# Audio tower on one core: router, expert-bias and state-spread products in rounded halves, with every engine's order written out by hand

## The chip, the core and the metric

One Trainium2 chip, one core. The metric is the device time in microseconds (us) of the slowest core, here the only one; lower is better. Engines are called as in the profile: PE (TensorE matmul), PEld (its weight load), DVE (VectorE), ACT (ScalarE), POOL (GpSimd), SP (SyncE, which issues nearly all DMAs).

## The reference, cut to what matters

```python
h = conv1d(x, w_eff)                      # 64 batches, 250 rows -> 235 rows, 64 channels, 16 taps
    # w_eff = cos(phases) * w_real - sin(phases) * w_imag
h = h + ssm(layernorm(h))                 # 2 layers on sequences of length 1:
    # xn = layernorm(x); xs, gate = split(xn @ in_w + in_b)
    # xc = silu(xs * tap + tap_b); B, C, dt = xc @ xproj_w
    # dt = softplus(dt @ dtproj_w + dtproj_b)
    # y  = (dt * sum_s(B * C) + D) * xc * silu(gate); x = y @ out_w + out_b + x
h = h + moe(layernorm(h))
    # logits = x @ gate_w + gate_b            (8 experts)
    # cw = softmax(logits), kept for the two largest, else 0
    # out = sum_e cw[e] * (gelu(x @ W1[e] + b1[e]) @ W2[e] + b2[e])
```

The sequence has length 1, so the state is dt times B times xc, and the sum over the states leaves one number, sum(B*C), for each token. That number has to be spread over the 128 inner channels: that is the "spread" below.

## The kernel before, in words

The 64 batches are worked in 16 chunks of 4 batches (`NCH`, `G`). A chunk has `W` = 472 columns, each with two tokens of 64 features on the 128 partitions. PE needs all of PSUM: bank 0 (`HEAD`) for the convolution and the first layer norm, banks 1 to 4 (`RING`) for the two layers, banks 5 and 6 (`HID`) for the router and the experts' hidden rows, bank 7 (`YB`) for the experts' sum.

A chunk passes these stages: transpose of x (`transpose_x`, L929), convolution in three products of rounded halves (`conv`, L939), layer norm (`center` L951, ACT's square L492, DVE's sum L690, POOL's power L435 and L440, DVE's scale L705, `turn` L960), layers 0 and 1 (`project_in` L974, `project_states` L982, `project_dt` L988, `spread_states` L994, `project_out` L1001 and L1006), a third layer norm, the router (`gate` L1017, then `gate_shift`, `gate_pick`, `gate_weigh` on DVE, L778 to L813), the turn of the expert weights into rows (`expert_weights` L1024, `weight_rows` L819), their way through DRAM so that they come back on all partitions (`cw_out` L363, `cw_in` L368), and 8 experts (`hidden` L1042, `gelu` L548 on ACT, `product` L824 on DVE, `expert_out` L1050), the sum with the residual (L831) and the turn back to tokens (`tokens` L1057, `to_tokens` L554).

Numbers are kept near float32 in two ways. Some products take float32 operands as they are. Others take an operand as a rounded high half (type fp32r, `ah`) and the rounded rest (`al`), in three products: high times high, low times high, high times low. In the parts that the change touches:

- `gate` makes for each of the 4 batches three products of 16 columns with `gwh` and `gwl`, the halves of the router's weights.
- `expert_bias` (L1031) is one float32 product of 16 rows, `b2z` by `cwT`, the rows of the expert weights; it opens the sum in bank 7.
- `bc_product` (L728) writes B times C in float32 (`bcp`), and `spread_states` multiplies it with a matrix of ones, one float32 product of 64 rows for each half of a chunk and each layer.

Every engine runs the function `step` of its own. In step t, chunk t is in the convolution, t-1 in layer 0, t-2 in layer 1, t-3 in the router and t-4 in the experts. The order within a step is written once for each engine and is the same in all steps, those at the ends included, where a stage without a chunk is just left out:

```python
        def run_steps(eng, step, depth):
            for t in range(depth + 1):
                step(*(t - k if t >= k else None for k in range(depth + 1)))
            with eng.Fori(1, NCH - depth) as i:
                step(*(i + depth - k for k in range(depth + 1)))
```

Engines meet through semaphores, and each works strictly in its order: what waits holds up all that stands behind it on that engine. Before step 0 comes the making of the tap weights: SP's loads, six small DVE operations on the angles, ACT's sine (L472), a DVE product with the cosine (L631), a POOL product with the sine (L429), their difference on DVE (L633) and 18 transposes on PE (L898). The layers' weights are folded on DVE (L642 to L658) and PE between the first convolution and the first `center`, and the experts' weights are split on DVE (L663 to L666) before the second layer norm of chunk 0.

## Time and profile before

| | |
|---|---|
| median of 3 runs | 780.44 us (779.22 to 780.69) |
| the profiled execution | 779.23 us |
| its span, first to last instruction | 777.4 us |
| mean granted PE clock | 0.968 of full speed |
| PE busy | 702.1 us, 90% |
| DVE busy | 579.6 us, 75% |
| ACT busy | 479.5 us, 62% |
| POOL busy | 214.2 us, 28% |
| share of the 16 DMA engines on the hardware queue | 32.0% |

Times in the profile are counted from the first instruction. A busy PE includes the time in which a matmul's columns run out of the array, so that neighbouring matmuls overlap: what one costs the engine is read from the start of one row to the start of the next. A float32 matmul leaves two records, so its counts are twice those of the program.

### The profile page before, as it was taken

Reading aid. Unit: us, or ns where it says so; the run is one execution under the profiler, and the core shown is the slowest. Engines: PE = TensorE matmul, PEld = TensorE weight load, DVE = VectorE, ACT = ScalarE, POOL = GpSimd, SP = SyncE. Lnnn points to the kernel's source line nnn. Section 1 sums busy time; section 2 is a strip of 40 time slices with the busy share of each in tenths; the row PEclk is TensorE's granted clock in tenths of the full one; section 3 lists DMA queues with packets and bytes.
Section 4 is the critical chain, followed back from the end, with each engine's and each line's share of the span. In section 5 each row is a group of like instructions: output and inputs, shape, how many; then the busy total and the mean of one; then the engine's idle time right before and its main releaser. Section 6 shows DMA issues by size and latency. Waiting matters only on the chain.

```text
span 777.4 us, 13476 instructions
## 1 busy us (share of the span) xinstructions
PE 702.1 (90%) x4017; PEld 412.5 (53%) x4017; DVE 579.6 (75%) x1134; ACT 479.5 (62%) x778; POOL 214.2 (28%) x167
## 2 busy tenths in 40 slices
PE   2685889999999999999999999999999999988866
PEld 1554455655655555655555555555555556454432
DVE  3234558889697887879797887878797887898644
ACT  2053547676667576667667666767667676776544
POOL 3113233324242331214242332313242322403100
PEclk9786989999999999999999999999999999999978
DMA  5000003325160705234160706143160706051633
GB/s 112 21 14 27 0 26 92 124 70 184 35 217 25 225 1 170 81 108 143 41 210 25 226 0 195 56 119 132 46 205 25 226 6 228 5 205 47 214 127 112
DMA packets 59520, 80.17 MB, mean 103 GB/s; under 512 B 5172, under 2 KB 59368, under 8 KB 59496
## 3 DMA queue, kind: packets, MB, share of 16 engines
q1 hardware_dynamic: 59496, 79.88, 32.0%
q8 instruction: 12, 0.20, 0.1%
q14 instruction: 12, 0.10, 0.0%
HBM read 67.80 MB, written 4.33 MB: 93 GB/s over the span
## 4 chain that ended last, share of the span: by engine, by line
PE 76%; issue 8%; DVE 7%; ACT 5%; POOL 3%; DMA 1%; ACTq 0%; SPq 0%; DVEq 0%; POOLq 0%
PE bank L1050 13%; PE bank L939 13%; PE bank L1042 12%; PE bank L974 6%; PE bank L988 6%; PE bank L982 6%; PE bank L951 5%; PE bank L1001 3%; ACT gl L548 2%; PE bank L1017 2%; POOL lnr L435 2%; PE bank L1031 2%; PE bank L960 2%; PE bank L1006 1%; DVE al L715 1%
## 5 line engine op out<-in xcount | busy, mean ns | idle before, releaser
L548 ACT ACTIVATE gl<-bank,vcol 128x472 f32<-128x472 f32 x256 | 154.9, 651 | 107.0 <-PE bank L1042 87.6
L824 DVE TENSOR_TENSOR gl<-gl,cwb 128x472 f32<-128x472 f32 x256 | 167.9, 684 | 18.6 <-DMA cwb<-cw_rows 12.6
L435 POOL TENSOR_TENSOR lnr<-lnve,nhalf 118x8 f32<-118x8 f32 x48 | 87.2, 1825 | 294.0 <-DVE lnve L699 244.4
L1050 PE MATMUL bank<-gl,w2s 128*64 128x472 f32 x512 | 126.2, 576 | 0.0
L445 POOL TENSOR_TENSOR u<-xc,u 128x472 f32<-128x472 f32 x64 | 74.3, 1189 | 185.7 <-ACT u L515 185.7
L1042 PE MATMUL bank<-ah,w1h 64*128 64x472 f32 x256 | 63.4, 491 | 21.9 <-ACT gl L548 18.9
L1042 PEld LDWEIGHTS bank<-ah,w1h 64*128 64x128 f32 x256 | 24.4, 187 | 84.4 <-ACT gl L548 63.8
L1050 PEld LDWEIGHTS bank<-gl,w2s 128*64 128x64 f32 x512 | 33.8, 136 | 58.6 <-issue 47.3
L515 ACT ACTIVATE u<-bank,bias_g 128x472 f32<-128x472 f32 x64 | 38.2, 651 | 34.4 <-PE bank L974 34.4
L744 DVE TENSOR_TENSOR dt<-bank,dt 128x472 f32<-128x472 f32 x64 | 40.0, 646 | 24.0 <-PE bank L994 21.9
L982 PE MATMUL bank<-xc,xpw 128*64 128x472 f32 x256 | 56.1, 560 | 0.9 <-ACT u L515 0.7
L988 PE MATMUL bank<-xc,wdt 128*128 128x472 f32 x128 | 55.8, 575 | 0.7 <-DVE bcp L728 0.7
L1042 PE MATMUL bank<-al,w1h 64*128 64x472 f32 x256 | 49.8, 382 | 0.0
L1042 PE MATMUL bank<-ah,w1l 64*128 64x472 f32 x256 | 49.7, 382 | 0.0
L526 ACT ACTIVATE ex<-bank,vcol 128x472 f32<-128x472 f32 x64 | 39.9, 648 | 13.7 <-PE bank L988 11.6
L738 DVE SCALAR_TENSOR_TENSOR dt<-bank,vcol,ex 128x472 f32<-128x472 f32 x64 | 42.2, 694 | 6.4 <-ACT ex L531 6.2
L509 ACT ACTIVATE xc<-bank,bias_x,vcol 128x472 f32<-128x472 f32 x64 | 44.0, 743 | 1.7 <-PE bank L974 1.0
L960 PE MATMUL bank<-ident,lna 118*128 118x118 f32 x192 | 29.7, 279 | 15.8 <-DVE lna L705 8.6
L750 DVE SCALAR_TENSOR_TENSOR dt<-dt,vcol,u 128x472 f32<-128x472 f32 x64 | 42.5, 704 | 0.1
L939 PE MATMUL bank<-xh,cwh 128*128 128x472 f32 x144 | 40.5, 432 | 1.4 <-DVE xl L678 1.4
L690 DVE TENSOR_REDUCE lnvar<-lnsq 118x8 f32<-118x512 f32 x48 | 32.6, 680 | 11.6 <-ACT lnsq L492 11.5
L548 ACT ACT_TABLE_LOAD x16 | 20.5, 1283 | 33.5 <-PE bank L1042 33.4
(137 smaller groups left out, 1312.5 us busy)
## 6 DMA issues: line engine op xcount, KB each, us to landing
cwb<-cw_rows SPq DMA_DIRECT2D x128, 472.0 KB, 7.7
xs<-in_x_dram SPq DMA_DIRECT2D x16, 250.0 KB
cfd<-cf SPq DMA_DIRECT2D x16, 236.0 KB, 2.2
h2d<-h SPq DMA_DIRECT2D x16, 236.0 KB, 2.3
out_dram<-acc SPq DMA_DIRECT2D x16, 234.0 KB
w1f<-in_L_ffn_W_dram SPq DMA_DIRECT2D x2, 256.0 KB
cw_rows<-cwT SPq DMA_DIRECT2D x16, 29.5 KB, 1.6
wr_s<-in_L_tok_w_real_dram SPq DMA_DIRECT2D x1, 256.0 KB, 4.2
```

The source lines that it names most:

```text
L435: pool.tensor_tensor(lnr[:, i, :], lnve[:, i, :], nhalf[:, :], ALU.pow).then_inc(ln_r[i], 1)
L445: pool.tensor_tensor(u0[l][:, half(h)], xc[l][:, half(h)], u0[l][:, half(h)], ALU.mult)\
L509: act.activation(xc[l][:, half(h)], RING[l][h][:, 0:W], ACT.Silu, bias=bias_x[:, l:l + 1], scale=tapw[:, l:l + 1]).then_inc(xc_ready[l], 1)
L548: act.activation(gl[e % NGL][:, half(h)], HID[h][:, 0:W], ACT.Gelu, bias=b1c[:, e:e + 1]).then_inc(gelu_done, 1)
L824: dve.tensor_tensor(gl[e % NGL][:, half(h)], gl[e % NGL][:, half(h)], cwb[:, e, h, :], ALU.mult)\
L939: mm = pe.matmul(HEAD[:, 0:W], w[:, j, :], v[:, :, j:j + U], start=(part == 0 and j == 0), stop=(part == 2 and j == JT - 1))
L960: mm = pe.transpose(lnbank(i)[:, cols(g)], lna[:, i, g * 128:(g + 1) * 128], ident[0:U, 0:U])
L974: mm = pe.matmul(RING[l][p][:, 0:W], w[rows(p), l, m * DI:(m + 1) * DI], v[l][rows(p), :], start=(n == 0), stop=(n == 2))
L982: mm = pe.matmul(RING[l][k][rows(h), 0:W], xpw[:, l, RK + k * DS:RK + (k + 1) * DS], xc[l][:, half(h)], start=True, stop=True)
L988: pe.matmul(RING[l][h][:, 0:W], wdt[:, l, :], xc[l][:, half(h)], start=True, stop=True)\
L1042: mm = pe.matmul(HID[p][:, 0:W], w[rows(p), e, :], v[2][rows(p), :], start=(n == 0), stop=(n == 2))
L1050: mm = pe.matmul(YB[rows(p), 0:W], w2s[:, e, :], gl[e % NGL][:, half(p)], start=False, stop=(e == E - 1))
```

## The change

It changes numbers' forms, orders, and the start.

1. **Router.** The weights' high and low halves stand side by side in one tile of 32 columns (`gwc`), beside a second tile with the high half and zeros (`gwz`); each batch takes two products of 32 columns in place of three of 16. DVE adds the two groups of 16 logits with one more operation.
2. **Expert bias.** `gate_weigh` writes the weights three more times: rounded twice, and the rest once. `expert_weights` turns 80 columns in place of 16. ACT copies 48 of the rows, rounded (`weight_halves`), and the bias is one rounded product of 48 rows.
3. **Spread.** ACT copies B times C rounded (`states_hi`), POOL subtracts (`states_lo`), and each spread is two rounded products of 64 rows.
4. **Start.** Both kinds of tap weights lie on 128 partitions, cosine and sine are one ACT operation, the product is one DVE operation in two parts, and 18 float32 products with a matrix of +1 and -1 (`fold`) subtract and transpose at once. The phases come over ACT's DMA queue. The second chunk's x is loaded ahead of the layers' weights.
5. **DRAM rows.** Each chunk has its own rows in DRAM, and each `cw_in` waits by itself for the products of the chunk before.
6. **Order.** All engines' orders are written out: chunks 0 and 1 ahead of a loop of six rounds, and what follows chunk 7 behind it. In the loop (`Fori(2, 8)`) each engine's order of the same stages differs from the one before; the places of which the prediction speaks are shown below the diff.

```diff
             def spread_states(l, h, c):
-                pe.wait_ge(bcp_ready[l], c + 1)
+                pe.wait_ge(bcl_ready[l], c + 1)
                 pe.wait_ge(dt_ready[l], 2 * c + h + 1)
-                pe.matmul(RING[l][h][:, 0:W], ones[rows(h), :], bcp[l][rows(h), :], start=True, stop=True)\
+                pe.matmul(RING[l][h][:, 0:W], onesr[rows(h), :], bch[l][rows(h), :], start=True, stop=False)
+                pe.matmul(RING[l][h][:, 0:W], onesr[rows(h), :], bcl[l][rows(h), :], start=False, stop=True)\
                     .then_inc(spread_done[l], 1)
...
                 for g in range(G):
-                    for n, (v, w) in enumerate(((ah, gwh), (ah, gwl), (al, gwh))):
-                        mm = pe.matmul(HID[0][0:U, g * EP:(g + 1) * EP], v[2][:, cols(g)],
-                                       w[:, :, :].rearrange("d p e -> d (p e)"), start=(n == 0), stop=(n == 2))
+                    for n, (v, w) in enumerate(((ah, gwc), (al, gwz))):
+                        mm = pe.matmul(HID[0][0:U, g * 2 * EP:(g + 1) * 2 * EP], v[2][:, cols(g)],
+                                       w[:, :, :, :].rearrange("d s p e -> d (s p e)"), start=(n == 0), stop=(n == 1))
...
             def expert_bias(c):
-                pe.wait_ge(cwT_ready, c + 1)
+                pe.wait_ge(cwH_ready, c + 1)
                 reuse(pe, acc_ready, c)
-                pe.matmul(YB[:, 0:W], b2z[:, :, :].rearrange("k p d -> k (p d)"), cwT[:, :], start=True, stop=False)\
-                    .then_inc(b2_done, 1)
+                pe.matmul(YB[:, 0:W], b2r[:, :], cwH[:, :], start=True, stop=False).then_inc(b2_done, 1)
...
+            def weight_halves(c):
+                act.wait_ge(cwT_done, c + 1)
+                reuse(act, b2_done, c)
+                act.copy(cwH[:, :], HID[1][0:3 * EP, 0:W]).then_inc(cwH_ready, 1)
+
+            def states_hi(l, c):
+                act.wait_ge(bcp_ready[l], c + 1)
+                reuse(act, spread_done[l], 2 * c)
+                act.copy(bch[l][:, :], bcp[l][:, :]).then_inc(bch_ready[l], 1)
...
+            def states_lo(l, c):
+                pool.wait_ge(bch_ready[l], c + 1)
+                reuse(pool, spread_done[l], 2 * c)
+                pool.tensor_tensor(bcl[l][:, :], bcp[l][:, :], bch[l][:, :].bitcast(F32), ALU.subtract)\
+                    .then_inc(bcl_ready[l], 1)
...
-                dve.tensor_tensor(cwt[:, :, :], lpw[:, :, :], lsel[:, :, :], ALU.mult).then_inc(cw_ready, 1)
+                weight = lpw[:, :, :].rearrange("u (g n) e -> u g (n e)", n=2)
+                picked = lsel[:, :, :].rearrange("u (g n) e -> u g (n e)", n=2)
+                dve.tensor_tensor(cwq[:, :, 4, :], weight, picked, ALU.mult).then_inc(cw_part, 1)
+                dve.tensor_tensor(cwq[:, :, 0, :].bitcast(F32R), weight, picked, ALU.mult).then_inc(cw_part, 1)
+                dve.tensor_tensor(cwq[:, :, 2, :].bitcast(F32R), weight, picked, ALU.mult).then_inc(cw_part, 1)
+                dve.wait_ge(cw_part, 3 * c + 3)
+                dve.tensor_tensor(cwq[:, :, 1, :].bitcast(F32R), cwq[:, :, 4, :], cwq[:, :, 0, :], ALU.subtract)\
+                    .then_inc(cw_ready, 1)
...
             def cw_in(e, c):
+                landed, free = held(16 * (c + 1)), held(2 * E * c - 2 * (E - 1 - e))
                 if e == 0:
-                    sp.wait_ge(cw_rows_in, 16 * (c + 1))
-                sp.dma_start(cwb[:, e, :, :], cw_rows[e].broadcast_to([128, 2, W])).then_inc(cwb_in[e], 16)
+                    sp.wait_ge(cw_rows_in, landed)
+                if not first(c):
+                    sp.wait_ge(prod_ready, free)
+                sp.dma_start(cwb[:, e, :, :], cw_rows[e, bass.ds(c, 1)].rearrange("c p w -> c p w").broadcast_to([128, 2, W]))\
+                    .then_inc(cwb_in[e], 16)
```

**PE, where a round of the loop ends and the next begins.** Before (banks 1 to 4 are the ring of the two layers; the branch is the loop's end; what comes next is the product of expert 1, the center of the first norm, the bias):

```order
L988 MATMUL bank<-xc,wdt 128x472 x4
L939 MATMUL bank<-xh,cwl 128x472 x9
L1024 MATMUL bank<-ident,cwt 16x118 x4
L1057 MATMUL bank<-ident,yh 118x128 x4
L939 MATMUL bank<-xl,cwh 128x472 x9
L1042 MATMUL bank<-ah,w1h 128x472 x2
L1042 MATMUL bank<-ah,w1l 128x472 x2
L1042 MATMUL bank<-al,w1h 128x472 x2
L994 MATMUL bank<-bcp,ones 128x472 x4
L294 REGISTER_ALU
L294 COMPARE_AND_BRANCH
```

Now, the end of a round (`expert_out` of expert 7, two time products, tokens, a time product, the expert weights' turn, a time product, the first third of the convolution):

```order
L2381 MATMUL bank<-gl,w2s 64x472
L2315 MATMUL bank<-xc,wdt 128x472 x2
L2388 MATMUL bank<-ident,yh 118x128 x4
L2315 MATMUL bank<-xc,wdt 128x472
L2355 MATMUL bank<-ident,cwq 80x118 x4
L2315 MATMUL bank<-xc,wdt 128x472
L2267 MATMUL bank<-xh,cwh 128x472 x9
```

and, in the round's beginning, from the low half of the first spread through expert 0 to the last third of the convolution and expert 1 (ahead of it stand `expert_bias`, the second third of the convolution and the high half of that spread):

```order
L2322 MATMUL bank<-bcl,onesr 128x472
L2373 MATMUL bank<-ah,w1h 128x472 x2
L2373 MATMUL bank<-ah,w1l 128x472 x2
L2373 MATMUL bank<-al,w1h 128x472 x2
L2320 REGISTER_ALU
L2321 MATMUL bank<-bch,onesr 128x472
L2322 MATMUL bank<-bcl,onesr 128x472
L2320 ISA
L2321 MATMUL bank<-bch,onesr 128x472
L2322 MATMUL bank<-bcl,onesr 128x472
L2267 MATMUL bank<-xl,cwh 128x472 x9
L2370 ISA
```

Between expert 0 and expert 1 there stood four spreads; now there stand two spreads and nine products of the convolution. The bias moved from behind expert 1's center to the round's first place, and behind the expert weights' turn only a time product and the first third of the convolution come ahead of it.

**ACT, at the beginning of a round of the loop, now** (lines 790 and 795 are softplus' exponential and logarithm, 810 is `states_hi`):

```order
L805 CAST cwH<-bank 48x472
L1003 ACT_TABLE_LOAD
L788 ISA
L790 ACTIVATE ex<-bank,vcol 128x472
L794 REGISTER_ALU
L795 ACTIVATE ex<-ex 128x472
L808 REGISTER_ALU
L810 CAST bch<-bcp 128x472
```

Before, one load of this table a step stood ahead of the router's exponential, and all of softplus followed it; now that load is still there at the round's end, and this is a second one in the round.

## Rows read from the trace of the kernel before

**Rows 1.** The page: busy time, share of the span and count of each engine

```profile
PE 702.1 (90%) x4017; PEld 412.5 (53%) x4017; DVE 579.6 (75%) x1134; ACT 479.5 (62%) x778; POOL 214.2 (28%) x167
```

**Rows 2.** Windows; columns: length, busy (count) of PE, PEld, DVE, ACT, POOL; clock, DMA

```profile
0.00:129.67 129.67, 89.30 (x436) 60.44 (x436) 58.62 (x121) 53.21 (x83) 34.68 (x44) 0.87 0.12 31
129.67:650.28 520.61, 506.52 (x2992) 299.07 (x2990) 429.22 (x831) 350.79 (x576) 157.11 (x108) 1.00 0.35 113
650.28:777.40 127.12, 106.25 (x594) 53.03 (x594) 91.77 (x184) 75.50 (x121) 22.41 (x15) 0.94 0.40 137
368.00:411.50 43.50, 42.25 (x250) 24.91 (x250) 35.70 (x70) 29.27 (x48) 13.10 (x9) 1.00 0.35 112
```

**Rows 3.** Waits of PE in the twelve steps: us, times, longest

```profile
PE bank L1042 <- ACT gl L548: 10.5, 11, 1.0
PE bank L974 <- DVE al L715: 3.6, 12, 0.3
```

**Rows 4.** Timeline of PE in one step: start, us, line, count

```profile
413.49 0.17 PE L1017 MATMUL bank<-gwh,ah 128*118 128x16 f32 x1
...
414.73 0.48 PE L974 MATMUL bank<-ah,inh 64*128 64x472 f32 x2
...
424.01 2.49 PE L939 MATMUL bank<-xh,cwl 128*128 128x472 f32 x9
426.34 0.57 PE L1024 MATMUL bank<-ident,cwt 118*16 118x118 f32 x4
...
430.00 1.85 PE L994 MATMUL bank<-bcp,ones 64*128 64x472 f32 x8
432.80 0.48 PE L1042 MATMUL bank<-ah,w1h 64*128 64x472 f32 x2 [0.95 <-ACT gl L548]
...
434.71 1.05 PE L1031 MATMUL bank<-cwT,b2z 16*128 16x472 f32 x2
435.70 0.48 PE L1042 MATMUL bank<-ah,w1h 64*128 64x472 f32 x2
```

**Rows 5.** Timeline of DVE: router and expert weights in the same step

```profile
414.83 0.23 DVE L778 TENSOR_TENSOR lgt<-bank,gbr 118x64 f32<-118x64 f32 x1 [3.02 <-PE bank L1017]
...
417.77 1.11 DVE L797 TENSOR_TENSOR lcd<-leq,rank 118x64 f32<-118x64 f32 x1
...
423.50 0.22 DVE L813 TENSOR_TENSOR cwt<-lpw,lsel 118x64 f32<-118x64 f32 x1
```

**Rows 6.** Timeline of POOL in the same step

```profile
416.46 4.64 POOL L445 TENSOR_TENSOR u<-xc,u 128x472 f32<-128x472 f32 x4 [11.27 <-ACT u L515]
```

**Rows 7.** Timeline of ACT: a table's load and what follows it

```profile
409.45 1.28 ACT L509 ACT_TABLE_LOAD   x1
410.75 2.80 ACT L509 ACTIVATE xc<-bank,bias_x,vcol 128x472 f32<-128x472 f32 x4
```

**Rows 8.** Groups by line: ACT's rounding copies and exponentials, POOL's products

```profile
L502 ACT CAST ah<-bank 128x472 fp32r<-128x472 f32 x48 | 26.7, 555 | 21.1 <-PE bank L960 17.0 <-PE bank L1042 2.9
...
L526 ACT ACTIVATE ex<-bank,vcol 128x472 f32<-128x472 f32 x64 | 39.9, 648 | 13.7 <-PE bank L988 11.6
...
L445 POOL TENSOR_TENSOR u<-xc,u 128x472 f32<-128x472 f32 x64 | 74.3, 1189 | 185.7 <-ACT u L515 185.7
...
L429 POOL TENSOR_TENSOR wk<-wi_s,cs 64x1024 f32<-64x1024 f32 x1 | 3.9, 3918 | 5.4 <-ACT cs L472 5.4
```

**Rows 9.** Timeline of PE from the first instruction to layer 1 of chunk 0

```profile
13.99 2.15 PE L898 MATMUL bank<-ident,wk 64*128 64x64 f32 x18 [13.99 <-DVE wk L633]
...
18.54 3.91 PE L939 MATMUL bank<-xh,cwh 128*128 128x472 f32 x9 [1.38 <-DVE xl L678]
...
38.55 1.02 PE L960 MATMUL bank<-ident,lna 118*128 118x118 f32 x4 [5.85 <-DVE hn L721]
...
41.98 0.76 PE L974 MATMUL bank<-ah,inh 64*128 64x472 f32 x2
...
69.58 1.05 PE L960 MATMUL bank<-ident,lna 118*128 118x118 f32 x4 [5.22 <-DVE lna L705]
```

More of the change, by code:

```diff
@@ L138, in audio_tower @@
         bcp = [sb(f"bcp{i}", [2 * DS, W]) for i in range(2)]
+        bch = [sb(f"bch{i}", [2 * DS, W], F32R) for i in range(2)]
+        bcl = [sb(f"bcl{i}", [2 * DS, W], F32R) for i in range(2)]
+        onesr = sb("onesr", [128, DI], F32R)
         lgt = sb("lgt", [U, NB, E])
@@ L174, in audio_tower @@
         s_pz = sem("pool_consts")
+        s_fold = sem("fold_ready")
         cmat_ready = sem("cmat_ready")
@@ new lines, in _ @@
+            load_taps()
+            load(0)
+            load(1)
+            load_layers()
+            load_experts()
+            keep_c(0)
+            load(2)
+            load(3)
+            keep_c(1)
+            keep_c(2)
+            load(4)
+            cw_out(0)
+            keep_h2(0)
+            cw_in(0, 0)
+            cw_in(1, 0)
+            cw_in(2, 0)
+            cw_in(3, 0)
+            cw_in(4, 0)
+            cw_in(5, 0)
+            cw_in(6, 0)
+            cw_in(7, 0)
@@ new lines, in _ @@
+            cw_in(2, 8)
+            cw_in(3, 8)
+            cw_in(4, 8)
+            cw_in(5, 8)
+            cw_in(6, 8)
+            cw_in(7, 8)
+            cw_out(9)
+            keep_c(11)
+            cw_in(0, 9)
+            cw_in(1, 9)
+            cw_in(2, 9)
+            load(13)
+            cw_in(3, 9)
+            keep_h2(9)
+            cw_in(4, 9)
+            cw_in(5, 9)
+            cw_in(6, 9)
+            store(8)
+            cw_in(7, 9)
+            cw_out(10)
+            keep_c(12)
@@ new lines, in _ @@
+            tokens(9)
+            center(0, 13)
+            hidden(2, 10)
+            project_out(0, 12)
+            spread_states(1, 1, 11)
+            hidden(3, 10)
+            center(1, 12)
+            expert_bias(10)
+            hidden(4, 10)
+            expert_out(0, 10)
+            project_out(1, 11)
+            expert_out(1, 10)
+            hidden(5, 10)
+            center(2, 11)
+            turn(0, 13)
+            hidden(6, 10)
+            expert_out(2, 10)
+            expert_out(3, 10)
```

2290 lines of the change are left out of this document (2007 added, 283 removed).

## The prediction

> **What bounds the kernel now.** I read first the busy times [rows 1]: PE is busy for 702.1 of 777.4 us, DVE, the next, for 579.6. The reader is to see that nothing else comes near PE, and that 75.3 us are lost on it somewhere. The windows say where [rows 2]. I cut at expert 1 of chunk 0 (129.67) and at expert 1 of chunk 12 (650.28), between which lie twelve steps with all stages in them. They take 520.6 us, 43.38 each (43.5 in the loop), and PE idles for 14.1 us in them. Before them PE idles for 40.4 us of 129.7 and its granted clock is 0.87; behind them it idles for 20.9 of 127.1, at 0.94. So there are three terms: front, twelve steps, end. In the twelve steps PE waits only for ACT's gelu ahead of expert 1 (10.5 us in 11 times) and for the low half of a turned norm (3.6 us in 12) [rows 3]. A step is PE's work plus 1.25 us of waiting, so what takes work off PE shortens each step, as long as nobody else is late.
>
> **One step, part by part.** Costs are from start to next start in PE's timeline [rows 4].
>
> - *Bias.* The float32 product at 434.71 holds PE until 435.70: 0.99 us. A rounded product of 472 columns costs a ninth of the convolution's third, 2.33 / 9 = 0.26 (24.01 to 26.34). I take 0.25, saved 0.74. Bounds: 0.5 saved (should the new row also wait a little for its copy) and 0.79.
> - *Router.* Twelve products from 413.49 to 414.73: 1.24 us, 0.103 each. Eight at the same pitch are 0.83: saved 0.41. A pitch for 32 columns stands in no row; the lower bound is that it grows with the columns by half (8 x 0.155 = 1.24, nothing saved), the upper 0.41. I take the upper, since 16 columns are so few that the weights' load must set the pitch.
> - *Spread.* Four products of 64 rows begin at 430.00, the last record ends at 431.85, so they hold PE for about 1.7 us, 0.42 each. Now there are eight rounded ones. At 0.2 each (a pass of half the array cannot cost more than the 0.26 of a full one) they are 1.6, at 0.26 they are 2.1. I take no change, bounds 0.2 saved and 0.4 lost.
> - *The wait of 0.95 us* ahead of expert 1 [rows 3, 4]. ACT must load a table and run two gelus between expert 0 and expert 1, 1.28 and twice some 0.6, 2.5 us [rows 7, 8]. Before, only 1.7 us of spreads stood between. Now two spreads (0.8) and the last third of the convolution (2.1 to 2.3) do: the wait goes, 0.95 saved. The 0.3 us for the norm's low half stays.
> - *New on ACT*: one copy of the weights and two of B times C at 0.555 [rows 8], and a second table load at 1.28: 2.95 us a step on an engine busy 29.3 of 43.5 [rows 2]. Hidden by ACT's idle time unless a chain runs over it. There is one: the expert weights' turn, copy 0.55, load 1.28, exponential 0.65, logarithm taken as long, 0.65, copy of B times C 0.55, POOL's subtraction 1.19 [rows 7, 8], with some 0.1 for each of six handovers, 5.5 us. In that time PE runs a time product (taken at 0.73), the convolution's first third (2.1 to 2.3), the bias (0.25) and its second third (2.33), 5.4 to 5.6 us, before it asks for the spread. It fits with nothing to spare; I price it at 0 and keep +0.5 for the range.
> - *New on POOL*: two subtractions at 1.19, 2.4 us on an engine busy 13.1 of 43.5 [rows 2, 8]: free as time.
> - *New on DVE*: one operation more in the router, three more for the weights, 0.23 each and some 0.02 between: 1.0 us on 35.7 [rows 2, 5]. This is on a chain. From the logits at 414.83 DVE needed until 423.72, 8.9 us, and PE came for the result at 426.34, with 2.6 to spare. In the new order a third of the convolution (2.33) and a time product (0.73) have moved behind the turn, and one pair of expert products (0.84) and the tokens (0.4) ahead of it: 0.8 left, less the 1.0 of new operations. So PE is 0.2 us late; should DVE still have products of the experts to finish when the logits come, up to 1.3. I take 0.3.
> - *SP*: each of the eight `cw_in` waits for products of the chunk before, long made at that place of its queue. Separate rows in DRAM take away a reuse of the same rows. Priced 0.
>
> A step: 43.49 - 0.74 - 0.41 - 0.95 + 0.3 = 41.7 us. Twelve of them against 520.6: **-20.2 us**. Bounds 41.0 and 42.8.
>
> **The front** [rows 9]. PE started at 13.99, after DVE, POOL and DVE had taken turns on the taps; these turns (POOL's product of 3.9 us [rows 8] and the difference after it) go. The 18 products are now float32 with 128 rows, dearer (0.25 to 0.5 each against 0.12). The convolution started at 18.54 and should start at about 15. From there to `turn` of chunk 0 at 38.55 lay folding of weights between convolution and `center`; it now stands behind `center`, beside ACT's and POOL's work on the norm: 4 to 5 us. Layer 0 should start at 33 in place of 41.98. Then DVE's split of the experts' weights, which held back the turn at 69.58 (5.22 us), is moved into gaps: 3 to 4 us more. The second chunk's x now blocks SP until PE has turned the first, near 8.5 us, and 17 loads of the layers' weights queue behind it; they are wanted at 22 and I price it at 0. Sum 9 + 4 = **-13 us**, bounds -8 and -17.
>
> **The end** [rows 2]. The four steps of the end have ever fewer stages. 1.15 us of PE's work goes for each of the chunks 12 to 15, 4.6; of the 20.9 idle I give the written-out order 3, and take back 0.6 for the longer router chain of the last chunk, where nothing else is left to run. **-7 us**, bounds -3 and -11.
>
> Sum -40.2: a span of 737.2. The profiled execution took 1.8 us more than its span and the median of the runs 1.2 more than the profiled one: **740 us**.
>
> **A rule weighed: the shared port.** In the step shown, POOL's products run from 416.46 to 421.10, and DVE's operation at 417.77, the same form as the one of 0.23 at 414.83, took 1.11 [rows 5, 6]. So a DVE operation on two SBUF operands stands still while POOL reads SBUF. The Trainium skill (SBUF — State Buffer, "Who interferes with whom") says that such a DVE instruction and a GpSimd one exclude each other for the whole instruction; by that rule, the trace agrees. It speaks against the change, which puts 32 subtractions more on POOL. In my order they fall where DVE reads PSUM, and cost nothing; if they do not, that is the second and third rival.
>
> **The rivals.**
> 1. *Only PE counts* (0.22). No lateness at the turn, the norm's 0.3 goes too: a step of 41.0, front -16, end -11. 520.6 - 492 = 28.6, with 27: 725 us. For it: PE at 97% in the twelve steps. Against: the 0.8 us spare at DVE's chain is used up.
> 2. *DVE is late at each turn* (0.17). Half of the seven weight operations fall under POOL's products and take 0.5 more on average, a subtraction meets a product: 1.3 more, a step of 43.0. 4.6 + 20 saved: 756 us.
> 3. *DVE becomes the bound, slower than before* (0.05). Both subtractions block DVE for all their length (2 x 1.19) and four two-input operations of the weights stand under POOL at 1.1 in place of 0.23 (3.5): 5.9 us on the cycle router, weights, turn, a step of 47.6. 12 x 4.2 = 50 lost, 20 gained at the ends: 811 us. It turns the sign from 3.4 us more a step on, 45.05.
> 4. *ACT's table loads cost more than their row* (0.05). Were ACT to stand still after each load as long again, the chain to the first spread would be 1.2 us too long in each step: 754 us. Against: the product after the load at 409.45 starts at 410.75, 1.30 later [rows 7]. The Trainium skill (ScalarE: Activation LUTs, "What ACT_TABLE_LOAD costs") adds a drain of 1.38 us to each switch; no row of this trace shows it behind a load.
> 5. *The router's products save nothing* (0.06): eight at 0.155, +0.41 for 16 chunks: 747 us.
>
> **How the numbers follow.** The forecast has what is left, 0.45, with its own range 730 to 750. 722 to 762 holds it, the first, second, fourth and fifth rival and the bounds of the terms. A change of less than 0.2% (1.6 us) cannot be told from none here; that would take a step 1.7 us longer than forecast and no gain at the ends, or one 3.4 us longer with it, little room: same 0.02. Slower has the third rival and a stall I haven't seen: 0.06. Faster 0.92.
>
> **What would show it.** In the windows of the changed kernel a step of 41.7; expert 1 without a wait for gelu; a wait for the expert weights (`cwq`) of some tenths; the bias at 0.25, the router at 0.83, eight spreads at 1.6; layer 0 of chunk 0 at 33. I am wrong in the mechanism if PE waits for `bcl` or `cwq` by over 1 us a step, or if most of the gain lies at the ends.

## The result, and the profile after

The change made the kernel slower: 790.64 us (785.63 to 793.48) against 780.28 beside it, a ratio of 1.0141 [1.0121, 1.0162]. Forecast was 740. The rows below are of the fastest of its four executions (785.63), so they show 6.4 us lost where the medians have 10.4.

The page of the changed kernel, its busy line, and the windows of the prediction's cut (expert 1 of chunk 0 at 128.18, of chunk 12 at 643.52), with one round of the loop as the last. They answer to [rows 1, 2]:

```profile
PE 705.9 (90%) x3955; PEld 409.1 (52%) x3955; DVE 596.8 (76%) x1205; ACT 515.4 (66%) x835; POOL 253.8 (32%) x202
```

```profile
0.00:128.18 128.18, 96.11 (x444) 64.64 (x445) 64.62 (x134) 54.88 (x87) 37.74 (x52) 0.85 0.15 41
128.18:643.52 515.34, 499.35 (x2931) 292.77 (x2930) 438.18 (x878) 380.59 (x621) 187.65 (x132) 0.99 0.37 113
643.52:783.80 140.28, 110.40 (x583) 51.74 (x582) 94.03 (x195) 79.92 (x127) 28.42 (x18) 0.91 0.39 123
362.40:403.80 41.40, 41.10 (x247) 24.20 (x246) 36.34 (x74) 31.90 (x53) 15.70 (x11) 1.00 0.40 118
```

The reader is to see that a round of the loop takes 41.40 us, better than the forecast 41.7, and that none of the three terms came out: the front gains 1.5 us for 13, the twelve steps 5.3 for 20.2 (twelve rounds at 41.4 would be 496.8, so the steps outside the loop are 18.5 too long), and the end loses 13.2 where 7 were to be gained. Of the 18.5 us, 12.4 are PE's idle time (16.0 in the twelve steps, where twelve rounds would have 3.6). In the end PE idles 29.9 us for 20.9 [rows 2], at a clock of 0.91 for 0.94. PE's waits over the whole span, the first six:

```profile
PE bank L2355 <- DVE cwq L1618: 13.4, 5, 4.2
PE bank L2257 <- DMA xs<-in_x_dram: 8.5, 1, 8.5
PE bank L2286 <- DVE lna L1501: 7.5, 3, 4.2
PE bank L2301 <- DVE al L1511: 7.0, 6, 1.5
PE bank L2373 <- ACT gl L822: 5.8, 9, 1.3
PE bank L2321 <- DVE dt L1534: 5.6, 5, 3.4
```

In place of gelu's 10.5 us in 11 times [rows 3] the expert weights (`cwq`) are waited for 13.4 us, in five places only, two of them of over 4 us. Where the time went is seen best by the start of the router's first product of each chunk:

| chunk | 0 | 1 | 2 | 3 | 8 | 9 | 10 | 12 | 13 | 14 | 15 | end |
|---|---|---|---|---|---|---|---|---|---|---|---|---|
| before | 113.1 | 153.7 | 196.0 | 239.5 | 457.0 | 500.5 | 544.0 | 631.0 | 672.1 | 708.7 | 739.8 | 777.4 |
| after | 103.5 | 149.8 | 193.8 | 238.3 | 446.0 | 494.2 | 538.7 | 622.3 | 662.1 | 708.4 | 744.0 | 783.8 |

Ahead by 9.6 us at chunk 0, by 1.2 at chunk 3, by 11.0 at chunk 8 (the loop's work), by 5.3 at chunk 10, by 0.3 at chunk 14, behind by 6.4 at the end. The long steps are 46.3 (chunk 0 to 1), 48.2 (8 to 9), 46.3 (13 to 14).

Chunk 8 to 9 shows what they have in common. DVE, POOL and PE of the changed kernel, the stretch from 454 to 461 (start, us):

```profile
455.36 0.20 DVE L1606 RECIPROCAL lrc<-lsm 118x8 f32<-118x8 f32 x1
455.60 1.16 DVE L1608 TENSOR_TENSOR lpw<-lex,lrc 118x64 f32<-118x64 f32 x1
456.79 1.11 DVE L1614 TENSOR_TENSOR cwq<-lpw,lsel 118x64 f32<-118x64 f32 x1
457.82 1.22 DVE L1615 TENSOR_TENSOR cwq<-lpw,lsel 118x64 fp32r<-118x64 f32 x1
458.96 1.21 DVE L1616 TENSOR_TENSOR cwq<-lpw,lsel 118x64 fp32r<-118x64 f32 x1
460.21 0.22 DVE L1618 TENSOR_TENSOR cwq<-cwq 118x64 fp32r<-118x64 f32 x1
```

```profile
455.50 1.18 POOL L593 TENSOR_TENSOR bcl<-bcp,bch 128x472 fp32r<-128x472 f32 x1 [14.47 <-ACT bch L810]
456.64 3.46 POOL L587 TENSOR_TENSOR u<-xc,u 128x472 f32<-128x472 f32 x3
```

```profile
460.49 0.81 PE L2355 MATMUL bank<-ident,cwq 118*80 118x118 f32 x3 [2.97 <-DVE cwq L1618]
```

POOL stood idle for 14.47 us, since the subtraction of B times C stands ahead of the gated products in its written order and waits for ACT's rounding; ACT's four gates (the gated products' inputs) had been ready between 450.2 and 452.0. Once it is let go, this subtraction and the three products behind it run back to back exactly under DVE's operations on the weights, and four of these take 1.11 to 1.22 us for 0.22. In the loop the gated products stand first: in the round above the five operations on the weights take 0.22 to 0.23 each (from 372.48), and PE doesn't wait. Already at 413.40, where POOL's first subtraction behind its loop (`states_lo(1, 8)`, at 413.30) stands ahead of a gated product, two of the five are hit (1.16 and 1.11) and PE waits 0.97. Behind the wait of 2.97 comes the lower clock level, 1.2 GHz for 2.4. Windows of the changed kernel around it, and at chunk 0, where four operations and the last are hit and PE waits 4.19 us:

```profile
453.00:459.80 6.80, 4.51 (x18) 1.73 (x14) 6.41 (x9) 4.62 (x8) 4.30 (x4) 1.00 0.00 1
459.80:466.60 6.80, 6.11 (x16) 4.64 (x17) 4.23 (x10) 4.03 (x7) 1.87 (x3) 0.50 0.00 0
118.50:121.90 3.40, 2.95 (x10) 2.65 (x11) 2.52 (x7) 2.02 (x4) 0.23 (x1) 0.50 0.04 9
```

In the step from chunk 13 to 14 the same kind of burst meets other operations of DVE: POOL idles for 4.33 us ahead of a subtraction, and of what DVE does under it and the four operations behind it, two clamps of the softplus take 2.68 us together from 682.24 (0.40 each elsewhere). There it is `dt` that is late:

```profile
677.53 1.18 POOL L593 TENSOR_TENSOR bcl<-bcp,bch 128x472 fp32r<-128x472 f32 x1 [4.33 <-ACT bch L810]
686.25 0.73 PE L2321 MATMUL bank<-bch,onesr 64*128 64x472 f32 x1 [3.38 <-DVE dt L1534]
```

### The profile page after: what moved, and what is told of

Same layout as the page of the kernel before. It is cut to its first block, busy times and chain, and to the rows that moved or that the text cites. A ratio compares the mean times of both kernels' runs of the same rounds, so it can differ in the third digit from the quotient of the medians.

```text
span 783.8 us, 13196 instructions
## 1 busy us (share of the span) xinstructions
PE 705.9 (90%) x3955; PEld 409.1 (52%) x3955; DVE 596.8 (76%) x1205; ACT 515.4 (66%) x835; POOL 253.8 (32%) x202
## 3 DMA queue, kind: packets, MB, share of 16 engines
HBM read 67.81 MB, written 4.33 MB: 92 GB/s over the span
## 4 chain that ended last, share of the span: by engine, by line
PE 38%; issue 31%; POOL 13%; DVE 9%; DMA 3%; ACT 3%; SPq 1%; POOLq 1%; DVEq 0%; ACTq 0%
PE bank L2381 8%; PE bank L2301 6%; PE bank L2373 5%; POOL lnr L577 5%; POOL u L587 4%; PE bank L2267 3%; PE bank L2309 3%; PE bank L2277 2%; PE bank L2286 2%; DMA cwb<-cw_rows 2%; POOL hc L600 2%; PE bank L2346 2%; POOL bcl L593 2%; PE bank L2329 1%; PE bank L2257 1%
## 5 line engine op out<-in xcount | busy, mean ns | idle before, releaser
L1629 DVE TENSOR_TENSOR gl<-gl,cwb 128x472 f32<-128x472 f32 x256 | 163.0, 670 | 27.8 <-DMA cwb<-cw_rows 14.6
L577 POOL TENSOR_TENSOR lnr<-lnve,nhalf 118x8 f32<-118x8 f32 x48 | 84.8, 1776 | 107.3 <-DVE lnve L1489 69.8
L587 POOL TENSOR_TENSOR u<-xc,u 128x472 f32<-128x472 f32 x64 | 79.3, 1257 | 118.1 <-ACT u L779 118.1
L593 POOL TENSOR_TENSOR bcl<-bcp,bch 128x472 fp32r<-128x472 f32 x32 | 39.5, 1246 | 128.6 <-ACT bch L810 128.6
L2373 PE MATMUL bank<-ah,w1h 64*128 64x472 f32 x256 | 69.2, 472 | 7.8 <-ACT gl L822 5.8
L582 POOL TENSOR_TENSOR lnr<-lnve,nhalf 118x8 f32<-118x8 f32 x16 | 29.1, 1820 | 132.2 <-DVE lnve L1495 132.2
L2315 PE MATMUL bank<-xc,wdt 128*128 128x472 f32 x128 | 61.9, 603 | 0.1
L2373 PE MATMUL bank<-al,w1h 64*128 64x472 f32 x256 | 55.8, 377 | 0.0
L2373 PE MATMUL bank<-ah,w1l 64*128 64x472 f32 x256 | 55.7, 376 | 0.0
L1540 DVE TENSOR_TENSOR dt<-bank,dt 128x472 f32<-128x472 f32 x64 | 40.0, 641 | 16.6 <-PE bank L2322 16.6
L790 ACT ACTIVATE ex<-bank,vcol 128x472 f32<-128x472 f32 x64 | 40.7, 654 | 17.7 <-PE bank L2315 17.3
L795 ACT ACTIVATE ex<-ex 128x472 f32<-128x472 f32 x64 | 36.8, 594 | 23.1 <-DVE ex L1528 22.9
L1528 DVE TENSOR_SCALAR ex<-ex 128x472 f32<-128x472 f32 x64 | 40.5, 643 | 14.6 <-ACT ex L790 14.5
L773 ACT ACTIVATE xc<-bank,bias_x,vcol 128x472 f32<-128x472 f32 x64 | 42.9, 743 | 5.3 <-PE bank L2301 5.2
```

What stands on the lines that cost most here:

```text
L577: pool.tensor_tensor(lnr[:, i, :], lnve[:, i, :], nhalf[:, :], ALU.pow).then_inc(ln_r[i], 1)
L587: pool.tensor_tensor(u0[l][:, half(h)], xc[l][:, half(h)], u0[l][:, half(h)], ALU.mult)\
L593: pool.tensor_tensor(bcl[l][:, :], bcp[l][:, :], bch[l][:, :].bitcast(F32), ALU.subtract)\
L1629: dve.tensor_tensor(gl[e % NGL][:, half(h)], gl[e % NGL][:, half(h)], cwb[:, e, h, :], ALU.mult)\
L2315: pe.matmul(RING[l][h][:, 0:W], wdt[:, l, :], xc[l][:, half(h)], start=True, stop=True)\
L2373: mm = pe.matmul(HID[p][:, 0:W], w[rows(p), e, :], v[2][rows(p), :], start=(n == 0), stop=(n == 2))
```

## The experiments

Ratios are to the kernel before, run on the same chip; "step" is from router to router in the loop.

| run | what | median us | ratio | step |
|---|---|---|---|---|
| (after) | the change | 790.6 | 1.0141 [1.0121, 1.0162] | 41.4 |
| pool_order | POOL's order at the ends | 774.0 | 0.9936 [0.9915, 0.9958] | 41.4 |
| loop_tail | loop's order behind the loop | 772.9 | 0.9911 [0.9894, 0.9927] | 41.4 |
| loop_all | and ahead of it | 771.9 | 0.9903 [0.9886, 0.9919] | 41.4 |
| unrolled | loop_tail without a loop | 775.4 | 0.9956 [0.9934, 0.9978] | 41.3 |
| no_halves | loop_tail, float32 spread | 774.2 | 0.9936 [0.9902, 0.9970] | 42.0 |
| old_router_bias | loop_tail, router and bias as before | 784.4 | 1.0075 [1.0051, 1.0099] | 42.0 |
| weight_copies | after, two copies for two products | 790.9 | 1.0147 [1.0110, 1.0184] | 41.4 |
| old_order_parts | old order, router and bias | 812.8 | 1.0446 [1.0427, 1.0466] | 45.1, 45.6 |
| old_order_all | and the halves | 843.0 | 1.0814 [1.0774, 1.0855] | 47.1, 48.5 |
| old_order_parts_2 | with the combined table | 768.0 | 0.9861 [0.9844, 0.9878] | 42.9 |
| old_order_all_2 | with it | 778.8 | 1.0000 [0.9983, 1.0016] | 43.2, 44.2 |
| end_mended | two mends on loop_tail | 764.8 | 0.9822 [0.9803, 0.9841] | 41.4 |
| filled_wait | idle products in a wait | 775.1 | 0.9956 [0.9941, 0.9970] | 41.4 |
| mended_2 | end_mended, copies, last chunks | 766.0 | 0.9826 [0.9797, 0.9854] | 41.4 |
| mended_filled | and idle products at the start | 762.9 | 0.9803 [0.9758, 0.9848] | 41.4 |

The theory is that the arithmetic and the loop gain, and that the written-out ends lose it, above all by POOL's order. Rivals: the arithmetic's new work on ACT and POOL, the length of the straight code, the loop's order.

**pool_order.** One rule in POOL's written parts, at all places where the two meet:

```diff
-            states_lo(1, 9)
             gated(1, 0, 9)
             gated(0, 0, 10)
             gated(0, 1, 10)
-            states_lo(0, 10)
             gated(1, 1, 9)
+            states_lo(1, 9)
+            states_lo(0, 10)
```

> The changed kernel with POOL's order alone changed in the written-out parts: each subtraction of the rounded B times C stands behind the gated products next to it, as in the loop. Theory (the subtraction ahead of the gated products holds POOL idle until ACT's rounding is there, and then puts four POOL products under DVE's weight operations, 1.10 to 1.22 each for 0.21 to 0.23): PE's waits for the weights at 114.8 (4.19), 162.8 (1.17) and 457.5 (2.97) shrink to 1 or less, and the half clock behind them (118.5 to 121.9, 459.8 to 466.6) goes: 7 us of waiting and 3 to 5 us of half clock, 780 (775 to 785). Rival A (these waits are only taken over by the next late thing): 788 to 792. Rival C (the later subtraction makes the spread late): slower than the changed kernel.

It gave 16.6 us between the medians, more than expected: 774.0 (the profiled executions, the fastest of each, are 13.0 apart). The same places of this kernel, DVE and then POOL:

```profile
448.69 0.22 DVE L1608 TENSOR_TENSOR lpw<-lex,lrc 118x64 f32<-118x64 f32 x1
448.95 1.09 DVE L1614 TENSOR_TENSOR cwq<-lpw,lsel 118x64 f32<-118x64 f32 x1
449.97 0.21 DVE L1615 TENSOR_TENSOR cwq<-lpw,lsel 118x64 fp32r<-118x64 f32 x1
450.11 0.21 DVE L1616 TENSOR_TENSOR cwq<-lpw,lsel 118x64 fp32r<-118x64 f32 x1
```

```profile
445.29 3.48 POOL L587 TENSOR_TENSOR u<-xc,u 128x472 f32<-128x472 f32 x3
448.73 1.24 POOL L593 TENSOR_TENSOR bcl<-bcp,bch 128x472 fp32r<-128x472 f32 x1
```

One operation is hit, not four. Of the 64 operations that write `cwq`, 10 took over 0.7 us in the changed kernel and 5 here; the wait of 4.19 is 1.17 and that of 2.97 is gone; two others stay as they were, 1.17 at chunk 1 and 4.14 at the last chunk. The time with half the clock fell from some 72 to some 51 us (sums over windows of 3 us). Nothing but the place of POOL's subtractions differs, so this is shown: their place in the written ends, with what follows from it, cost the change 16 of its 790 us, and turned its sign.

It is not all that the written-out orders cost. Between the routers of chunks 0 and 12 lie 517.9 us in the kernel before, 518.8 in the change and 511.6 here, where twelve rounds of the loop would have 496.8. The step from chunk 8 to 9 is still 46.8: the wait for the weights is gone, and one for `h` has come behind it, with 3.4 us at the lower clock after it:

```profile
474.41 0.78 PE L2277 MATMUL bank<-cmat,h 128*118 128x128 f32 x2 [2.22 <-DVE h L1554]
```

**loop_tail, loop_all, unrolled.** The loop runs to i = 10, the rest is its body with the missing stages left out; loop_all does so in front too; unrolled is loop_tail without a loop.

```diff
-            with pe.Fori(2, 8) as i:
+            with pe.Fori(2, 11) as i:
...
-            conv(1, 11)
-            spread_states(0, 0, 10)
...
+            expert_bias(11)
+            conv(1, 14)
+            spread_states(0, 0, 13)
```

> The changed kernel, its loop run to i = 10 and all that comes behind it (i = 11 to 15) in the loop's own order, with the stages of chunks past 15 left out. Theory (the loss lies in the orders written out behind the loop): the router of chunk 8 is at 446.0 as after; from there each step is 41.4, so chunk 12 is at 611.6 where the changed kernel has 622.3 and the kernel before 631.0; the end behind it takes the 146.4 us of the kernel before less 2.1 for each of about three steps, 140: span 752, time 755 (750 to 762), so faster than both. Rival A (the arithmetic itself, ACT's and POOL's new work, costs as soon as stages are missing): the end is no shorter than the changed kernel's 161.5 from chunk 12, span 773. Rival B (the written order is good and the loop's order is worse there): 785 or more.

> As loop_tail, and the part ahead of the loop too in the loop's order (i = -4 to 1 with the missing stages left out, the one-time weight work kept ahead of the stage that it stood before). Theory: the written front is 9.6 us ahead of the kernel before at the router of chunk 0 and only 1.2 at that of chunk 3, with steps of 46.3, 44.0 and 44.5; in the loop's order chunk 0 is later by up to 5, and the steps are 42 to 43: 4 us less than loop_tail (0 to 8), 751. Rival (the front's order is good, and its steps are long by the half clock and the start's waits): 0 to 10 more than loop_tail.

> The same order of every engine's work as loop_tail, with no loop at all: the nine rounds are written out as straight code too. Theory (the order of the work, not the length of the code, cost the changed kernel its time): within 2 us of loop_tail's 772.9, steps of 41.4. Rival (fetching straight code holds the engines up: the changed kernel has eight written-out steps behind its loop): each of the nine steps longer than 41.4 by 0.5 or more, 777 or above.

Up to chunk 12 loop_tail did as expected and a little better (608.8), its steps from chunk 3 to 12 all 41.3 or 41.4, but its end took 162.9 us, as rival A said, and not 140: 772.9. loop_all's front is 8 us later at chunk 0 (111.1) and at chunk 3 only 1.3 earlier (234.9 against 236.2): the same time. Unrolled has steps of 41.3, so the straight code doesn't hold up the steps. As a whole it is a little slower than loop_tail, by 0.45% (the two intervals do not overlap), more than the theory's 2 us; its 1.8 us of span over loop_tail are less than what one step, from chunk 0 to 1, has more (46.7 for 44.5, where the lower clock fell otherwise). The long end of loop_tail starts with a wait of 3.61 us. PE, ACT and POOL of loop_tail there:

```profile
661.95 0.60 PE L1984 MATMUL bank<-ident,cwq 118*80 118x118 f32 x4
662.39 0.96 PE L1944 MATMUL bank<-xc,wdt 128*128 128x472 f32 x2
663.28 0.48 PE L1991 MATMUL bank<-cwH,b2r 48*128 48x472 f32 x1
667.37 0.76 PE L1950 MATMUL bank<-bch,onesr 64*128 64x472 f32 x1 [3.61 <-POOL bcl L554]
```

```profile
662.59 0.55 ACT L733 CAST cwH<-bank 48x472 fp32r<-48x472 f32 x1
663.15 1.28 ACT L1080 ACT_TABLE_LOAD   x1
664.45 0.65 ACT L718 ACTIVATE ex<-bank,vcol 128x472 f32<-128x472 f32 x1
665.00 0.59 ACT L723 ACTIVATE ex<-ex 128x472 f32<-128x472 f32 x1
665.48 0.57 ACT L738 CAST bch<-bcp 128x472 fp32r<-128x472 f32 x1
```

```profile
666.13 2.51 POOL L554 TENSOR_TENSOR bcl<-bcp,bch 128x472 fp32r<-128x472 f32 x2 [6.26 <-ACT bch L738]
```

This is the prediction's chain of 5.5 us from the turn of the weights to the first spread, 5.0 here (662.39 to 667.37). In the loop the convolution's thirds lie over it; behind chunk 15's convolution only a time product and the bias do, 1.4 us.

**no_halves, old_router_bias.** Two parts of the arithmetic undone on loop_tail.

```diff
-    pe.matmul(RING[l][h][:, 0:W], onesr[rows(h), :], bch[l][rows(h), :], start=True, stop=False)
-    pe.matmul(RING[l][h][:, 0:W], onesr[rows(h), :], bcl[l][rows(h), :], start=False, stop=True)
+    pe.matmul(RING[l][h][:, 0:W], ones[rows(h), :], bcp[l][rows(h), :], start=True, stop=True)
```

```diff
-    pe.matmul(YB[:, 0:W], b2r[:, :], cwH[:, :], start=True, stop=False)
+    pe.matmul(YB[:, 0:W], b2z[0:EP, :, :].rearrange("k p d -> k (p d)"), cwT[:, :], start=True, stop=False)
...
```

> As loop_tail, but the spread of B times C again one float32 product of the unrounded values for each half (no rounding on ACT, no subtraction on POOL, no rounded halves). Theory 1 (the rounded halves are neither gain nor loss as PE's time, which is what the prediction said; they take 1.1 us of ACT and 2.4 us of POOL each step off the engines' slack only): the same as loop_tail within 3 us. Theory 2 (eight products hold PE for longer than four: busy 2.60 a step for 1.85): steps shorter by 0.3 to 0.75, 5 to 10 us less. Theory 3 (halves gain on PE, since the two row halves run side by side): 3 to 8 us more.

> As loop_tail, but with the router in twelve products of 16 columns and the expert bias one float32 product from the unrounded weights (and ACT's copy of their rounded part gone). Theory (these two parts are the gain that the prediction said: 0.41 and 0.74 a step): a step of 42.3 to 42.6 in the loop for 41.4, 785 to 790 in all. Rival (PE's rows of them are shorter, but something else sets the step): within 5 us of loop_tail.

The halves gain 0.6 us a step, which none of the prediction's terms had: PE needs 2.02 us for three spreads and expert 0's rows side by side (377.73 to 379.75), and 2.42 with float32 spreads (373.92 to 376.34); that is 0.40 of it, the rest was not taken apart. But the time is the same within the spread of no_halves' seven runs (768.8 to 777.8, its trace is of the fastest): without them the steps from chunk 13 on are 40.0 and 37.3 in place of 44.1 and 38.5, and the front is shorter. So they earn in the loop about what they cost at the ends. Router and bias together are worth 0.64 a step, not 1.15: the bias holds PE for 0.41 (335.67 to 336.08) against 0.98, the router for 0.91 against 1.32; these make 0.98, and where the other 0.34 went is open.

**weight_copies.** On the changed kernel, to see what stands still under POOL:

```diff
-    dve.tensor_tensor(cwq[:, :, 0, :].bitcast(F32R), weight, picked, ALU.mult)
+    dve.tensor_copy(cwq[:, :, 0, :].bitcast(F32R), cwq[:, :, 4, :])
...
```

> The changed kernel, every order as in it; of the four weight operations of DVE the second and third no longer multiply two arrays of SBUF but copy the first's result. Theory (an operation of DVE with two SBUF inputs stands still for the rest of a POOL product, and one with a single input does not): the two copies take 0.2 each at the routers of chunks 0 and 8 where they took 1.21 and 1.21 under POOL's products, so PE's waits for the weights there fall from 4.19 and 2.97 to about 2 and 1; the time falls by 3 to 8 us, 783 to 788. Rival (DVE is slow there for another reason, and copies are as slow): the copies take 1 us and more, time within 2 us of the changed kernel's 790.

The theory fell here. DVE and POOL of this kernel:

```profile
115.18 1.15 DVE L1608 TENSOR_TENSOR lpw<-lex,lrc 118x64 f32<-118x64 f32 x1
116.36 1.10 DVE L1614 TENSOR_TENSOR cwq<-lpw,lsel 118x64 f32<-118x64 f32 x1
117.50 1.07 DVE L1616 CAST cwq<-cwq 118x64 fp32r<-118x64 f32 x1
118.49 1.22 DVE L1617 CAST cwq<-cwq 118x64 fp32r<-118x64 f32 x1
```

```profile
115.06 2.32 POOL L593 TENSOR_TENSOR bcl<-bcp,bch 128x472 fp32r<-128x472 f32 x2 [4.73 <-ACT bch L810]
117.34 3.45 POOL L587 TENSOR_TENSOR u<-xc,u 128x472 f32<-128x472 f32 x3
```

A rounding copy with one SBUF input takes 1.07 and 1.22 under POOL's products and subtractions, 0.19 elsewhere; the softplus clamp, an operation with a scalar, 1.1 on average and up to 1.41 for 0.40. Of this kernel's DVE operations that begin under a POOL operation, those that read PSUM (0.64 to 0.71 either way), the reductions and the reciprocal (0.20 to 0.22, the long one 0.68) and the operations on 8 columns (0.17) are not held. The Trainium skill (SBUF — State Buffer, "Who interferes with whom") says that copies, casts and operations with a scalar can take the port shared with GpSimd too, and that a reduction on trn2 can't; by that rule, the trace agrees. PE's waits of 4.19 and 2.94 stayed, and the time.

**old_order_parts, old_order_all**, and again as **_2.** The order of the kernel before on all engines, with the new parts put in at one place each:

```diff
                 softplus_exp(0, 1, i + 3)
+                states_hi(1, i + 2)
+                states_hi(0, i + 3)
...
+                weight_halves(i + 1)
                 gelu(0, 0, i + 1)
```

The two `states_hi`, and POOL's `states_lo` behind its four gated products, are in old_order_all alone. Both have the change's new start and its rows in DRAM.

> The router's eight products and the rounded bias product (with ACT's copy of the weights ahead of the first gelu), and the changed kernel's one-time weight work, all in the order of the kernel before on every engine, its loop and its ends; the spread stays one float32 product of unrounded values. Theory (in the loop these two parts gave 0.64 a step, and the end of the kernel before, 146 us from the router of chunk 12, is the better one): a step of 42.7 to 43.0 for 43.5 and an end of 143 to 146; 766 to 771. Rival (ACT's copy ahead of gelu makes the wait for gelu in the old order longer by as much as PE saves): the step stays at 43.3 to 43.6, 775 or more.

> As old_order_parts, with the spread's rounded halves too: ACT's two copies behind the second exponential, POOL's two subtractions behind the gated products. Theory (the halves give 0.63 a step on PE where their chain is covered; in the old order the whole convolution lies ahead of the spread, so it is): 42.0 to 42.4 a step, 757 to 763. Rival (the new work on ACT ahead of the logarithms makes dt or the low halves late, and PE waits in each step): 43 or more a step, no faster than old_order_parts.

Both lacked the line that loads exponential and logarithm as one table, so ACT changed tables at each turn from one to the other; their times tell of that and not of the arithmetic. With that line:

> Old_order_parts with the line that it lacked and the kernel before has: the table for exponential and logarithm together, loaded ahead of each step's exponentials (without it ACT loaded five tables of 1.28 us a step for two). Three loads fewer are 3.8 us of ACT, so the 2.2 us wait for the weights' copy ahead of expert 0 goes. Theory as for old_order_parts: 42.7 to 43.0 a step, 766 to 771 in all. Rival (ACT's copy makes the wait for gelu, 0.95 a step in the old order, longer): 43.3 to 43.6 a step, 775 or more.

> Old_order_all with the same line. Theory as there (the halves give 0.63 a step where their chain is covered): 42.0 to 42.4 a step, 757 to 763. Rival (ACT's two more copies ahead of the logarithms make the spread or the gelu late): no faster than old_order_parts_2.

As expected, router, bias and the new start alone gain, with no engine's order touched: 768.0 us. The router of chunk 0 is at 103.6 for 113.1 and the lead stays (186.0 for 196.0 at chunk 2); steps are 42.9. The end is 150.5 us for 146.4, though, in the same order: PE waits 2.93 us at 670.12 for ACT's copy of the weights, and at the last chunk 3.91 for the weights themselves, where the kernel before waited 3.12. The halves on top, whose theory said 757 to 763, gain nothing here: 778.8, as PE's waits in the loop (330 to 470) say, of old_order_parts_2 and then of old_order_all_2:

```profile
PE bank L1741 <- ACT gl L707: 3.8, 4, 1.0
```

```profile
PE bank L1764 <- ACT gl L717: 6.0, 4, 1.5
PE bank L1764 <- ACT cwH L700: 1.0, 4, 0.3
```

Gelu is 1.5 us late for 1.0, the weights' copy 0.3, and six of the rounds have 3.4 us at the lower clock, 44.2 us for 43.2. The halves pay in the new order's loop alone.

**end_mended, mended_2.** The first mends the two things found, POOL's order in front and the chain at the end; the second adds the copies and moves the last chunk's expert products.

```diff
-            states_lo(0, 15)
...
-            states_hi(0, 15)
...
+                    pe.matmul(RING[l][h][:, 0:W], ones[rows(h), :], bcp[l][rows(h), :], start=True, stop=True)
```

> Loop_tail with two edits: POOL's subtractions behind the gated products ahead of the loop (as in pool_order), and the spread of B times C as one float32 product of unrounded values where the convolution no longer lies between (layer 0 of chunk 15, layer 1 of chunks 14 and 15), with no rounding and no subtraction there. Theory (the chain ACT copy, POOL subtraction has no cover once the convolution's thirds are gone; the 3.6 us wait for the low halves at 663.8 and the half clock behind it cost the end 5 us; POOL's order costs the front 3): the router of chunk 2 at 188.7, of chunk 12 at 603, the end 158: 763 (759 to 767). Rival (another wait takes its place in the end, the expert weights or the norm): the end stays at 162, 768 or more.

> End_mended with the two copies of weight_copies, and with the last chunk's first two expert products (and ACT's activations of them) put ahead of the last but one chunk's turn to tokens, where end_mended's PE waits 3.04 us for the sum (at 728.99). Theory: the wait for the weights at the router of chunk 0 (1.8) and the one for the sum shrink by 1 and 2 to 3 us, and less half clock follows: 761 (758 to 764). Rival (the last chunk is set by ACT's activations, which the turn now holds up): as end_mended, 765.

end_mended is 764.8 us, 1.8% faster than the kernel before: chunk 2 at 188.9, chunk 12 at 605.6, chunk 13 to 14 in 40.3 us for 44.1, all near what was expected. It has both mends at once; against loop_tail the first shows at chunk 2 (188.9 for 191.7), the second in the end's length (159.2 for 162.9). mended_2 missed its 761 and is no better.

**filled_wait, mended_filled.** Products of constants in place of idling, which change no result:

```diff
+            fill(16)
             spread_states(0, 0, 15)
```

> Loop_tail with 16 idle products (128 rows, 472 columns of constants, into a bank that nothing reads any more) on PE ahead of the first spread of chunk 15, where loop_tail's PE waits 3.6 us at 663.8 and then has the half clock from 667 to 679. They take the place of the wait and no other work. Theory (the waits cost twice, by themselves and by the half clock that comes behind them): the clock stays at its full level until past 700 and the step from the router of chunk 13 to that of chunk 14 falls from 44.1 to 39 to 41; 768 in all (766 to 770). Rival (the half clock there is not PE's idling but something else, or the stretch is not bound by PE): step and time as loop_tail, within 1.5 us.

> Mended_2 with 16 idle products of 472 columns on PE ahead of layer 0's turn of chunk 0, and 12 ahead of layer 1's, where PE waits 4.20 and 3.18 us and then has the half clock for 15 and 11 us. Theory (the half clock at the start comes of PE's idling and costs time): the clock stays whole past 45 or at least falls later, 2 to 6 us less than mended_2. Rival (the start is a chain through ACT and DVE, which PE's clock hardly shortens): within 1.5 us of mended_2.

filled_wait missed: the step from chunk 13 is 41.8 for 44.1, but unrolled, of the same order, has 42.6 there without it, and the whole is 775.1, no better than loop_tail's 772.9. The clock, before the wait, behind it and after:

```profile
652.50:667.00 14.50, 13.94 (x69) 6.28 (x68) 12.88 (x32) 12.45 (x20) 5.78 (x5) 1.00 0.05 19
667.00:673.00 6.00, 5.42 (x27) 3.93 (x25) 4.98 (x8) 5.36 (x10) 2.53 (x2) 1.00 0.67 177
673.00:679.00 6.00, 4.52 (x20) 2.30 (x22) 6.00 (x11) 2.96 (x6) 0.00 (x0) 0.72 1.05 378
```

It stays whole for 6 us more and falls behind the next waits. At the start the same did more. The stretch 30 to 45 of mended_2, then of mended_filled:

```profile
30.00:45.00 15.00, 10.32 (x33) 4.91 (x33) 4.61 (x12) 7.07 (x10) 3.65 (x3) 0.54 0.06 18
```

```profile
30.00:45.00 15.00, 11.98 (x55) 7.74 (x55) 6.00 (x16) 8.98 (x13) 5.32 (x5) 0.95 0.06 17
```

Chunk 0's router is 5.4 us earlier (97.2 for 102.6). Of the whole time 3.1 us are left, and the two intervals overlap, so this gain is likely and not shown.

## Why the prediction was wrong

- **The failed step: the written-out orders were priced as if they were as good as the loop's.** Forecast were -20.2 for the twelve steps, -13 for the front and -7 for the end; the profiled execution has -5.3, -1.5 and +13.2. The misses are 14.9, 11.5 and 20.2 us.
- **The step in the loop was right**, 41.4 for 41.7, but its terms less so: router and bias 0.64 for 1.15, the spread +0.6 saved for "no change", gelu's wait gone as said, the weights not late at all for 0.3. "Free as time" for POOL and "hidden" for ACT's 2.95 us held there: PE has no wait in a round.
- **"Twelve of them against 520.6".** The change has six rounds in a loop; the other steps of the twelve are written out, each engine in an order of its own, and I priced them as rounds. The order listings were there to read: POOL's shows `states_lo(1, 9)` ahead of three gated products. The steps outside the loop are 18.5 us too long. POOL's order is a part of this: by pool_order 7 us between the routers of chunks 0 and 12. The rest goes with the other engines' orders: with the loop's order behind the loop the same stretch is 505.6 us, with it in front too (loop_all) 496.0, twelve rounds and no more, though there chunk 0 comes 8 us later.
- **The front, "-13"**: the convolution at 16.91 (forecast 15), layer 0 at 34.35 (forecast 33) and the router of chunk 0 9.6 us early, so the mechanism and most of the size were right, and old_order_parts_2 keeps that gain. In the change the step to chunk 1 gives back 5.6 us of it (46.3 for 40.7), 3.3 of these by POOL's order (43.0 in pool_order), and the next two steps 2.7 more.
- **The end, "-7", was of the wrong sign.** "Of the 20.9 idle I give the written-out order 3" rested on no row. The end lost 13.2. I had worked out the chain that shows it, "it fits with nothing to spare", and didn't ask what covers it where the convolution is missing. The new work costs there in the old order too: 150.5 us from the router of chunk 12 with router and bias, 153.1 with the halves, for 146.4 before.
- **The port rule was weighed and judged wrongly**: "in my order they fall where DVE reads PSUM". In a round they fall on the softplus clamps (1.36 for 0.40 at 378.51), which costs PE nothing; in the written-out parts they and the products behind them fall on the weights' operations. The third rival's mechanism (four of these at 1.1 for 0.23) is what happened, at 3.8 us for its 3.5 (4.70 for 0.88 at chunk 8). I placed it in every step; it comes in full at two chunks, 0 and 8, and the sign turned by what these and the ends cost together. The fourth rival's price for a table load isn't seen: in loop_tail the activation behind the load at 663.15 starts at 664.45, 1.30 later. The fifth is out too, the router saves its 0.41 of PE. The bias holds PE for 0.41, not 0.25.
- **My own mark for a wrong mechanism**, waits for `cwq` by over 1 us a step, was not reached: 13.4 us in all. It was a mark for the mean of steps, and the loss was in single ones.

What stays open is the end: from the router of chunk 12 it takes 146.4 us before, and 157.5 to 163.5 in every version of the new order, with the loop's or the written end (161.5 in the change). old_order_all_2, which has all of the change's arithmetic, takes 153.1, so the new work accounts for some 7 of the 15 us and the order for the other 8. (The new order also has a little more of PE's work behind that router, 689 of its instructions for 671.) The chain above and the clock are parts of it; the rest wasn't taken apart.

## What to carry to other kernels

A pipeline's ends are not shorter rounds: for each chain that a full round hides, ask which stage covers it, and what the order does where that stage is missing. In a hand-written order, an operation that waits for a late input must not stand ahead of work that is ready, least of all on an engine whose burst then holds up another. Try new arithmetic in the old order first: here router, bias and the new start were worth 1.4% in it, and everything at once lost 1.4%.

## What the runs showed of the hardware that I had not expected

- Casts and wide operations with a scalar, SBUF to SBUF, stand still under POOL's products and subtractions as two-input ones do (1.07 and 1.22 us for 0.19; 1.1 for 0.40).
- Products on different halves of PE's rows run side by side: spreads and hidden rows of the changed kernel start 0.13 to 0.18 us apart and take 0.37 to 0.48 each. PE's timeline there:

```profile
338.37 0.48 PE L2321 MATMUL bank<-bch,onesr 64*128 64x472 f32 x1
338.51 0.47 PE L2373 MATMUL bank<-ah,w1h 64*128 64x472 f32 x1
338.69 0.37 PE L2322 MATMUL bank<-bcl,onesr 64*128 64x472 f32 x1
338.82 0.37 PE L2373 MATMUL bank<-ah,w1l 64*128 64x472 f32 x1
```

- Three more table loads of 1.28 us for each chunk (101 in old_order_parts for 52) cost 44.8 us over the kernel (812.8 for 768.0), 2.8 for each chunk: about a quarter of their 3.8 us was hidden.
- Time and mean clock of one kernel vary together: the change took 785.6 us at 0.954 and 793.5 at 0.946, no_halves 768.8 at 0.962 and 777.8 at 0.948. Where the lower level fell in the executions without a trace is not known.
